# Cross attention: scaling the attention outputs instead of the probabilities

## The diff under test

The probabilities stay unnormalised: VectorE only takes the reciprocals. GpSimd splits each reciprocal into three bf16 parts (`split`, five operations of 128x16, at the start of each step). TensorE transposes the parts (`rd_ps`, in the bank of `n_ps` and `y_ps`), and VectorE copies them to SBUF. Eight bf16 matmuls (`spread`) with a constant 0/1 matrix add the parts up and lay each head's reciprocal over its 64 output rows, four in each of two groups, in the bank `tq_b`. ScalarE copies the value products to a new tile `o`, and VectorE multiplies `o` by the spread reciprocals into `oT`, 128x512 for each group. The constant comes in with one more load. Two pieces of VectorE's work move to earlier slots: `nT` from slot 2 to slot 0, the residual `r` with its statistics from slot 3 to slot 1.

```diff
--- before.py
+++ after.py
@@ -110,6 +110,7 @@
     load(K.wx1_in, K.wq1[:], A["L1_xattn_Wq"])
     load(K.wx1_in, K.wkv1[:], A["L1_xattn_Wkv"])
     load(K.wx1_in, K.wout[:], A["L1_xattn_Wout"].rearrange("(c p) d -> p c d", p=128))
+    load(K.wx1_in, K.spread_of[:].rearrange("p c m -> p (c m)").bitcast(F32), A["c_spread_of"])
     load(K.wx1_in, K.bout[:], A["L1_xattn_bout"].partition_broadcast(128))
     for n, w in enumerate(("w_gate", "w_up")):
         load(K.wb_in, K.wbraw[:, n, :].rearrange("p (c i) -> p c i", c=4),
@@ -139,6 +140,7 @@
     K.qg = sb("qg_scaled", [128, 1])
     K.wq1 = sb("wq1", [D, INNER])
     K.wkv1 = sb("wkv1", [D, 2 * INNER])
+    K.spread_of = sb("spread_of", [128, INNER // 128, 128], BF16)
     K.wout = sb("wout", [128, INNER // 128, D])
     K.bout = sb("bout", [128, D])
     K.wbraw = sb("wb_raw", [128, 3, FB])
@@ -1172,13 +1174,17 @@
         rden = sb("rden", [S, 2, NH1])
         prob = sb("prob", [S, 2, NH1, 2 * S])
         probT = sb("probT", [S, 4, 4, S])
+        rd3 = sb("rden3", [S, 2, 128], BF16)
+        rest = sb("rden_rest", [S, 2, NH1])
+        rd3T = sb("rden3T", [128, 2, S], BF16)
+        o = sb("o", [128, 2, C, S])
         oT = sb("oT", [128, 2, C, S])
         r = sb("r", [S, 2, D])
         mask8 = sb("mask8", [1, NB, S], mybir.dt.uint8)
         mrow = sb("mask_row", [128, NB, S], BF16)
         onesr = sb("ones_row", [128, S], BF16)
         Bk = K.bank
-        n_ps, y_ps = Bk[0][:, 0:256], Bk[0][:, 256:384]
+        n_ps, y_ps, rd_ps = Bk[0][:, 0:256], Bk[0][:, 256:384], Bk[0][:, 384:448].bitcast(BF16)
         proj, pT_b, tq_b, score, o_b = Bk[1:3], Bk[3], Bk[4], Bk[5:7], Bk[7]
 
         mask_in, prep, prep2, mzero = sem("mask_in"), sem("prep"), sem("prep2"), sem("mask_zero")
@@ -1188,8 +1194,9 @@
         raw_s, qkg_s = sem("raw"), sem("qk_pool")
         v_p, v_c, tq_p, tq_d, tq_a = sem("v_ps"), (sem("v_dve"), sem("v_act")), sem("tq_ps"), sem("tq_dve"), sem("tq_act")
         s_p, mx, ex, rd_s = sem("s_ps"), sem("mx"), sem("ex"), sem("rden")
-        pn_s, pT_p, pT_d, pT_a, pv_p = sem("prob"), sem("pT_ps"), sem("pT_dve"), sem("pT_act"), sem("pv_ps")
-        oT_s, y_p = sem("oT"), sem("y_ps")
+        pT_p, pT_d, pT_a, pv_p = sem("pT_ps"), sem("pT_dve"), sem("pT_act"), sem("pv_ps")
+        rd3_zero, part_s, rd3_s, rd3_p, rd3T_s = sem("rden3_zero"), sem("part"), sem("rden3"), sem("rden3_ps"), sem("rden3T")
+        spread_p, o_s, oT_s, y_p = sem("spread_ps"), sem("o"), sem("oT"), sem("y_ps")
         r_s, stat2, agg2, veps2_s, rst2, x_s = (sem("r"), sem("stat2"), sem("agg2"), sem("veps2"), sem("rst2"),
                                                 sem("x_new"))
         xb_s = sem("x_bias")
@@ -1208,10 +1215,31 @@
         def _(pool):
             nc.gpsimd.memset(mrow[:].rearrange("p b s -> p (b s)").bitcast(F32), 0.0).then_inc(mzero, 1)
             nc.gpsimd.memset(onesr[:], 1.0).then_inc(prep2, 1)
+            nc.gpsimd.memset(rd3[:].rearrange("p b s -> p (b s)").bitcast(F32), 0.0).then_inc(rd3_zero, 1)
             pool.wait_ge(K.wx1_in, K.n_in[K.wx1_in.name])
             pool.wait_ge(prep2, 1)
 
-            def body(t, p):
+            def split(i, b):
+
+                wait(pool, rd_s, i * 4 + 4)
+                wait(pool, rd3_p, i - 1)
+                wait(pool, rd3_s, i)
+                left = rden[:, b]
+                for n in range(3):
+                    part = rd3[:, b, NH1 * n:NH1 * n + NH1]
+                    wait(pool, part_s, i * 4 + 2 * n)
+                    cut = nc.gpsimd.tensor_copy(part, left)
+                    if n == 2:
+                        cut.then_inc(rd3_s, 1)
+                        break
+                    cut.then_inc(part_s, 1)
+                    wait(pool, part_s, i * 4 + 2 * n + 1)
+                    nc.gpsimd.tensor_tensor(rest[:, n], left, part, ALU.subtract).then_inc(part_s, 1)
+                    left = rest[:, n]
+
+            def body(t, p):
+                if live(t - 5, NB):
+                    split(t - 5, (t - 5) % 2)
                 for c, i in ((5, t - 3), (0, t - 2), (1, t - 2), (2, t - 2), (3, t - 2), (4, t - 2)):
                     if live(i, NB):
                         wait(pool, ss_s, i * NC + (c + 1))
@@ -1268,12 +1296,8 @@
                     if s % 2 and live(i4, NB):
                         h0 = 2 * (s - 1)
                         wait(dve, ex, i4 * 8 + (s + 1))
+                        wait(dve, rd3_s, i4 - 1)
                         nc.vector.reciprocal(rden[:, b4, h0:h0 + 4], den[:, b4, h0:h0 + 4]).then_inc(rd_s, 1)
-                        wait(dve, rd_s, i4 * 4 + (s + 1) // 2)
-                        for h in range(h0, h0 + 4):
-                            last = nc.vector.tensor_scalar(prob[:, b4, h], prob[:, b4, h], rden[:, b4, h:h + 1], None,
-                                                           ALU.mult)
-                        last.then_inc(pn_s, 1)
                     c, i = chunk_at(s, 1, t)
                     if c is not None and live(i, NB):
                         wait(dve, sq_s, i * NC + (c + 1))
@@ -1315,6 +1339,17 @@
                         nc.vector.tensor_scalar(dst, tq_b[:].rearrange("p (c s) -> p c s", c=4),
                                                 K.colsx[:, 4:5] if c < 2 else K.qg[:], None, ALU.mult
                                                 ).then_inc(tq_d, 1)
+                    i, b, g = (t - 6, p, 1) if s == 2 else (i5, (p - 5) % 2, 0)
+                    if s in (2, 5) and live(i, NB):
+                        wait(dve, spread_p, i * 2 + g + 1)
+                        wait(dve, o_s, i * 2 + g + 1)
+                        wait(dve, y_p, i - 1)
+                        nc.vector.tensor_tensor(oT[:, b, 4 * g:4 * g + 4], tq_b[:].rearrange("p (c s) -> p c s", c=4),
+                                                o[:, b, 4 * g:4 * g + 4], ALU.mult).then_inc(oT_s, 1)
+                    if s == 3 and live(i5, NB):
+                        wait(dve, rd3_p, i5 + 1)
+                        wait(dve, spread_p, (i5 - 1) * 2)
+                        nc.vector.tensor_copy(rd3T[:, (p - 5) % 2], rd_ps).then_inc(rd3T_s, 1)
                     i, b = t, p
                     if s == 1 and live(i, NB):
                         nc.vector.bn_stats(bn[:, 0], K.CTX[:, i, :]).then_inc(stat, 1)
@@ -1331,7 +1366,7 @@
                                                            rstd[:, b, n:n + 1], ALU.subtract, ALU.mult)
                         last.then_inc(zn_s, 1)
                     i, b = t - 1, (p - 1) % 2
-                    if s == 2 and live(i, NB):
+                    if s == 0 and live(i, NB):
                         wait(dve, n_p, i + 1)
                         wait(dve, y_p, i - 5)
                         wait(dve, qk_p, (i - 1) * NC)
@@ -1342,7 +1377,7 @@
                                                            ALU.mult, ALU.add)
                         last.then_inc(nT_s, 1)
                     i, b = t - 7, (p - 7) % 2
-                    if s == 3 and live(i, NB):
+                    if s == 1 and live(i, NB):
                         wait(dve, y_p, i + 1)
                         wait(dve, xb_s, i + 1)
                         nc.vector.tensor_tensor(r[:, b], y_ps, xb[:, b], ALU.add).then_inc(r_s, 1)
@@ -1374,9 +1409,9 @@
                     for g, (i, b) in ((0, (i5, (p - 5) % 2)), (1, (i6, b6))):
                         if s == (5, 1)[g] and live(i, NB):
                             wait(act, pv_p, i * 8 + (4 * g + 4))
-                            wait(act, y_p, i - 1)
-                            nc.scalar.copy(oT[:, b, 4 * g:4 * g + 4], o_b[:].rearrange("p (c s) -> p c s", c=4)
-                                           ).then_inc(oT_s, 1)
+                            wait(act, oT_s, (i - 2) * 2 + g + 1)
+                            nc.scalar.copy(o[:, b, 4 * g:4 * g + 4], o_b[:].rearrange("p (c s) -> p c s", c=4)
+                                           ).then_inc(o_s, 1)
                     if s % 2 == 0 and live(i4, NB):
                         wait(act, pT_p, (i4 - 1) * 8)
                         wait(act, rd_s, (i4 - 1) * 4)
@@ -1422,6 +1457,7 @@
             pe.wait_ge(K.wx1_in, K.n_in[K.wx1_in.name])
             pe.wait_ge(prep, 2)
             pe.wait_ge(prep2, 1)
+            pe.wait_ge(rd3_zero, 1)
 
             def values(i, b, s):
 
@@ -1430,7 +1466,7 @@
                 else:
                     wait(pe, pT_d, i * 4 + s // 2 + 1)
                 if s % 4 == 0:
-                    wait(pe, oT_s, i * 2 + s // 4)
+                    wait(pe, o_s, i * 2 + s // 4)
                 if s == 0:
                     wait(pe, v_c[0], i * 2 + 2)
                     wait(pe, v_c[1], i * 2 + 2)
@@ -1442,12 +1478,26 @@
                                                 start=(src == 0), stop=(src == 1), skip_group_check=True)
                 last.then_inc(pv_p, 1)
 
+            def spread(i, b, g, i3):
+
+                if g:
```

(34 more changed lines are left out.)

## The program it belongs to

```python
qn = rmsnorm(q, qn_g) * scale
kn = rmsnorm(k, kn_g)
sim = jnp.einsum('bhid,bhjd->bhij', qn, kn)
...
attn = jax.nn.softmax(sim.astype(jnp.float32), axis=-1).astype(sim.dtype)
out = jnp.einsum('bhij,bhjd->bhid', attn, v)
out = out.transpose(0, 2, 1, 3).reshape(b, m, h * d)
return out @ Wout + bout
```

## The kernel as it stood

| what | value |
| --- | --- |
| time, median of 3 | 1970.04 us |
| profiled execution, its own time | 1971.47 us |
| profiled execution, span | 1969.7 us |
| TensorE busy | 1660.5 us (84%) |
| TensorE weight loads busy | 1177.8 us (60%) |
| VectorE busy | 1489.6 us (76%) |
| ScalarE busy | 1037.5 us (53%) |
| GpSimd busy | 828.7 us (42%) |

### Profiler output for the unedited kernel

One profiled execution on the slowest core, in us unless ns is written; L12 is line 12 of the kernel. 1 busy time (PEld: TensorE's weight loads), 2 busy tenths in 40 slices (PEclk: granted clock), 3 DMA queues, 4 the chain that ended last, 5 costly groups with the idle time before them and its releaser, 6 DMA issues. The chain is left out here.

```text
span 1969.7 us, 36662 instructions
## 1 busy us (share of the span) xinstructions
PE 1660.5 (84%) x12393; PEld 1177.8 (60%) x12393; DVE 1489.6 (76%) x3772; ACT 1037.5 (53%) x2728; POOL 828.7 (42%) x1209
## 2 busy tenths in 40 slices
PE   5999978499999957758999999999999999997444
PEld 3666657377777746634666666666666666665222
DVE  4777766745555569957888888888888888875898
ACT  4777751122222223336666766666666666663454
POOL 2444443100000025467555655655665555540234
PEclk9999986599999978978999999999999999999555
DMA  8100000000000000000000000000000000000000
GB/s 209 40 2 2 2 2 1 0 1 1 1 1 1 1 0 1 1 1 1 1 1 1 1 1 1 1 1 1 1 1 1 1 1 1 1 1 1 9 18 18
DMA packets 25898, 16.57 MB, mean 8 GB/s; under 512 B 4489, under 2 KB 25073, under 8 KB 25586
## 3 DMA queue, kind: packets, MB, share of 16 engines
q1 hardware_dynamic: 25714, 14.23, 2.7%
HBM read 12.13 MB, written 2.10 MB: 7 GB/s over the span
## 5 line engine op out<-in xcount | busy, mean ns | idle before, releaser
L1387 ACT ACTIVATE e_prob<-psum,e_neg_max 128x256 f32<-128x256 f32 x512 | 235.9, 473 | 287.7 <-DVE e_neg_max L1291 287.7
L1220 POOL TENSOR_TENSOR e_rs<-e_ssm,minus_half 128x8 f32<-128x8 f32 x192 | 320.8, 1671 | 16.0
L1291 DVE TENSOR_REDUCE e_neg_max<-psum 128x2 f32<-128x512 f32 x256 | 164.1, 683 | 33.4 <-PE psum L1473 33.4
L840 ACT ACTIVATE c_gate<-psum 128x512 f32<-128x512 f32 x112 | 67.0, 598 | 226.6 <-PE psum L850 226.6
L1274 DVE TENSOR_SCALAR e_prob<-e_prob,e_rden 128x256 f32<-128x256 f32 x512 | 167.9, 391 | 4.5
L1218 POOL TENSOR_SCALAR e_ssm<-e_ss 128x8 f32<-128x8 f32 x192 | 47.4, 247 | 290.3 <-DVE e_ss L1280 290.3
L1456 PE MATMUL psum<-ident,e_prob 128*128 128x128 f32 x1024 | 156.7, 276 | 11.9 <-ACT e_probT L1394 5.8
L1504 PEld LDWEIGHTS psum<-ident,e_qk 128*128 128x128 f32 x768 | 96.2, 142 | 116.3 <-issue 89.2
L1280 DVE TENSOR_REDUCE e_ss<-e_sq 128x8 f32<-128x512 f32 x192 | 129.6, 676 | 46.0 <-ACT e_sq L1368 42.0
L1456 PEld LDWEIGHTS psum<-ident,e_prob 128*128 128x128 f32 x1024 | 116.0, 141 | 66.2 <-issue 44.6
L371 ACT ACTIVATE a_prob<-psum,a_neg_max 128x128 f32<-128x128 f32 x512 | 142.1, 430 | 12.4 <-DVE a_neg_max L307 12.4
(11 more groups left out here) (262 smaller groups left out, 4023.5 us busy)
## 6 DMA issues: line engine op xcount, KB each, us to landing
ctx_tok<-in_ctx SPq DMA_DIRECT2D x4, 512.0 KB, 8.1
out_dram<-f_xo SPq DMA_DIRECT2D x32, 64.0 KB, 1.5
x_tok<-in_x SPq DMA_DIRECT2D x4, 448.0 KB, 6.6
wkv<-in_L_xattn_Wkv SPq DMA_DIRECT2D x1, 1024.0 KB, 6.5
expert_of<-in_c_expert_of SPq DMA_DIRECT2D x1, 704.0 KB, 6.1
wg<-in_L_ffn_w_gate SPq DMA_DIRECT2D x1, 704.0 KB, 5.8
wu<-in_L_ffn_w_up SPq DMA_DIRECT2D x1, 704.0 KB, 6.9
wd<-in_L_ffn_w_down SPq DMA_DIRECT2D x1, 704.0 KB, 6.8
```

What stands on the lines that cost most here:

```text
L1220: nc.gpsimd.tensor_tensor(rs[:, c], ssm[:, c], K.half[:, 0:8], ALU.pow).then_inc(rs_s, 1)
L1291: nc.vector.tensor_reduce(neg_max[:, b4, h0:h0 + 3:2], score[odd][:].rearrange("q (h k) -> q h k", h=2), AX, ALU.max, negate=True).then_in ...
L1387: last = nc.scalar.activation(prob[:, b4, h], score[odd][:, 256 * n:256 * n + 256], ACT.Exp, bias=neg_max[:, b4, h:h + 1], accum_out=den[: ...
```

## Measured

Change in run time: +0.67%.

The changed kernel takes 1985.07 us (median of 5 runs, 1981.38 to 1986.42), the kernel before 1969.91 us beside it. The ratio is 1.0067 with an interval of 1.0052 to 1.0083: slower by about 15 us, just above the predicted range of 1938 to 1984 us, and slower where faster was forecast. The profiled execution has a span of 1979.8 us.

The account below looks back on a forecast made before the run. The prediction took TensorE to bound the cross-attention stage. Its terms, -1.6 + 0.7 + 0.6 = -0.3 us a step, times 32 images about -9 us, gave 1961 us, range 1938 to 1984.

Parts of the forecast that it names:

- TensorE as the bound: Cross-attention stage: TensorE, busy 191.87 of 200 us, is the limit; VectorE's relief pays only through waits it causes on TensorE.
- VectorE's sum: VectorE's total work per step: falls from about 25 to 21.5 us, with 5.3 us of normalisations taken off.
- The gain, sized at 1.6 us a step: TensorE's waits, mostly at the second value projection: an earlier VectorE could give back 1.6 us a step.
- TensorE's new work, +0.7: Eight bf16 matmuls and one transpose added on TensorE: at most 0.9 us a step, likelier 0.7.
- the bank's wait, +0.6: First spread, right behind the probability transposes: TensorE waits about 0.6 us for VectorE to empty the single transpose bank.
- GpSimd: The change's five small operations on GpSimd: it has room for them.
- The other way: Two extra bank turns per step stall TensorE, little idle returns: +0.5 us a step, 1986 us; chance of slower 0.30.

## Looking back

### Why the prediction was wrong

A step of the pipeline handles one image in eight slots (`s` in the code). The transpose bank is the single PSUM bank `tq_b`; the spreads are the new bf16 matmuls that lay the reciprocals out in it; the mask matmuls open the scores of slots 0, 2, 4 and 6.

**The main cause.** The change slowed the kernel, from 1969.91 to 1985.07 us, because of where it puts VectorE's work. It moves the residual sum with its statistics, 0.73 us, from slot 3 to slot 1, in front of the row maxima of slot 2. These maxima release ScalarE's exponentials, and behind them, on ScalarE, the copies and squares that VectorE's next sums and maxima wait for: a loop of the two engines that sets the step. With the residual sum put directly behind the maxima, and nothing else changed, the kernel took 1973.06 us (ratio to the kernel before 1.0002, interval 0.9991 to 1.0013) and the step fell from 29.19 to 28.68 us. A second piece stands in the same loop: the multiply of slot 5, ahead of the maxima of slot 6. Moved alone into a gap in which VectorE waits for squares, it gave 0.31 us a step, and the kernel took 1975.92 us. These two moves together with a third, the multiply of slot 2 ahead of the query scaling, gave 1962.78 us.

**The step that failed: TensorE as the bound.** The prediction took TensorE, busy for 191.87 of 200 us, for the limit, and VectorE for an engine that "pays only through waits that it causes on TensorE". On that ground it counted VectorE's work by its sum and left its places out: the residual sum's move, which the diff shows, has no term in it. VectorE's sum did fall as forecast (173.82 to 143.91 us in 200), and the time went up. TensorE's waits are real but short, and as long as the loop is the longer, one taken away at one place comes back at another: with the first spread put behind the value projections its wait of 0.57 us was gone, and the mask matmuls of slot 0 started 0.59 us later in the step; the kernel took 1982.79 us (ratio 1.0056, 1.0037 to 1.0074).

The Trainium skill, page "Perfetto Trace Analysis", section "Identifying the Most-Contended Engine", calls the engine with the highest occupancy the most contended and says to optimise it first, but also that the busy share of matmuls is no good measure of how near TensorE is to its roof. The second half agrees with this case: the busy share of 96% hid a wait of 1.56 us on the weight side, only 0.73 us of which showed as idle. For TensorE the section goes by the busy share of the weight loads (and by the share of peak arithmetic) instead. The weight loads were busy for 126.39 of 200 us, 63%, so by that measure VectorE, at 87%, comes first; that the order of VectorE's work alone brought 1985 us to 1963 agrees with it. But occupancy does not say which of VectorE's work counts: 5.3 us of it left out gave 0.96 us a step, and 0.73 us in another place moved the step by 0.51.

**The gain, sized at 1.6 us a step.** The mechanism was right: the value projection waited since ScalarE was late, and ScalarE since VectorE's maxima were. The size was not. With the normalisations left out altogether the kernel took 1947.74 us and the step 0.96 us less (28.83 to 27.87). The estimate took nearly every wait of TensorE as VectorE's fault. In slot 1 the normalisations filled time in which VectorE waits for ScalarE's squares anyway, so they cost nothing there; after the change this wait is 0.75 us instead of 0.22.

**TensorE's new work, +0.7, and the bank's wait, +0.6.** As sizes both were near: a group of four spread matmuls takes TensorE 0.23 us (start of the first to start of what follows, 1421.54 to 1421.77), two groups and the transpose about 0.5 us, and the first spread's wait is 0.57 us. As terms of a sum they failed, since TensorE does not set the changed kernel's step: without that wait the kernel was no faster, and when, on top of the residual sum's move, the second multiply was put earlier, so that the other wait on the bank (0.29 us there) ended, that added nothing either (1974.25 against 1973.06 us).

**GpSimd.** That it has room held: no wait of TensorE for GpSimd shows after the change.

**The other way.** The time named for it, 1986 us, is what came, by another cause: the bank's extra turns stall TensorE as described, but without effect on the step of the changed kernel. They count once the loop is shorter. With only the multiply of slot 5 moved, the mask matmuls of slot 0 start 2.22 us into the step, as early as in the fastest version, so by this trace TensorE's own work and stalls make the step of 28.88 us, near the 28.83 before; all three moves, which end the stall behind the second spread, bring it to 28.34.

**What stays open.** The steps' growth, 32 times 0.36 us, covers the 10.1 us by which the two profiled executions differ; that the medians differ by 15 was not traced further (each kernel's times spread over 5 to 7 us). The move of `nT` from slot 2 to slot 0 was not tried alone; its 0.72 us of VectorE (1417.53) stand ahead of the wait of 0.75 us for ScalarE's squares, so the trace gives no sign that it costs time. What sets the step of 28.34 us in the fastest version was not tested.

### What to carry to other kernels

In a software pipeline whose engines hand work back and forth, ask of each moved or new instruction what stands behind it in its engine's program, and which engine that releases. Its own length on a relieved engine says little: 5.3 us fewer on VectorE gave 0.96 us, and 0.73 us at a bad place took half of that back. Put new work into a stretch where the engine waits for an input that the work does not need (here ahead of the sum of squares), and let what releases another engine go first; a short wait that repeats on a 96% busy engine is a candidate for the limit only if removing it does not make another one longer.

### What the runs showed of the hardware

Small bf16 matmuls were cheap beside fp32 ones: four of 128x128 took TensorE 0.23 us (1421.54 to 1421.77), four 128x128 fp32 transposes 0.43 us (1416.66 to 1417.09), each from its start to that of the next group. The scaling of four heads' probabilities took VectorE 1.14 us in most slots before the change, but 1.93 us in slot 3 (1419.16), where GpSimd's 128x512 multiply ran at the same time (1419.27 to 1420.42); that one slowed the other was not tested.
